# A two-layer transformer with a routed expert layer: the router batch by batch, rotation in pieces, expert blocks rolled

## The diff under test

The router no longer runs after the last step. For batches 0 to 2 it runs in pieces beside the units of the steps that follow each batch's attention (table `ROUTE`); only batch 3 (`ROUTE_LAST`) runs after the last output product. Each expert has its own region of 2048 slots in DRAM, so a batch's slots are known without the counts of later batches and its 8 scatters are issued at once; the whole region array (18176 rows in place of 5888) is cleared beforehand, three pieces in each of twelve steps. After the last batch VectorE works out a table of the row at which each block starts, which the loads and stores read; results go back into the same rows. The inverse root of the router's norm moves from ScalarE to GpSimd.

The rotation of a projected tile (first layer) is issued as three pieces, beside three units that follow each other, in place of one run. The expert blocks are rolled: the last three down products of block j-1 stand between the first up tiles of block j, the next block's transposes come after up tile 5, and the last four splits of a block's weights come in that block itself.

```diff
+SPARE_BLOCKS = BLOCKS - TOPK * T // SLOTS
+SLOT_ROWS = E * T + SPARE_BLOCKS * SLOTS
+CLEAR_WIDTH = KT * S
+CLEARS = range(0, SLOT_ROWS // P * H, CLEAR_WIDTH)
+CLEARS_PER_STEP = 3
...
+TURN_AT, TAKE_AT = 5, 6
...
-                 *spread("norm_rows", 2, (2, 4, 6, 8)), ("rows", 2, 11, 0), ("rows", 2, 19, 1),
+                 *spread("norm_rows", 2, (9, 10, 12, 13)), ("rows", 2, 19, 0), ("rows", 2, 27, 1),
...
+ROUTE = (*spread("route_stats", 0, (15, 16, 18, 19)), ("route_gather", 0, 20), ("route_scale", 0, 22),
+         *spread("route_rows", 1, (0, 1, 2, 3)), ("route_turn", 1, 9, 0), ("route_turn", 1, 11, 1),
+         ("logits", 1, 13), ("route_logits", 1, 14), ("route_exp", 1, 16), ("route_top", 1, 17), ("ranks", 1, 20),
+         ("route_slots", 1, 21), ("scatter", 1, 27))
+ROUTE_LAST = (*spread("route_stats", 0, (15,) * QT), ("route_gather", 0, 15), ("route_scale", 0, 15),
+              *spread("route_rows", 0, (15,) * QT), ("route_turn", 0, 15, 0), ("route_turn", 0, 16, 1),
+              ("logits", 0, 17), ("route_logits", 0, 17), ("route_exp", 0, 17), ("route_top", 0, 17), ("ranks", 0, 18),
+              ("route_slots", 0, 18), ("scatter", 0, 18))
...
+PIECES = 3
...
+def rotations_at(n):
+    return [(which, of, piece) for piece in reversed(range(PIECES))
+            for kind, which, of in EVENTS.get(n - 1 - piece, [])
+            if kind == "project" and which != T_V and layer(of) == 0]
...
-        slot_rows = nc.dram_tensor("slot_rows", (BLOCKS * SLOTS, H), F32).ap()
-        slot_results = nc.dram_tensor("slot_results", (BLOCKS * SLOTS, H), F32).ap()
+        slot_rows = nc.dram_tensor("slot_rows", (SLOT_ROWS, H), F32).ap()
...
+            def clear_rows(chunks):
+                sp.wait_ge(rows_zeroed, 1)
+                for at in chunks:
+                    n = min(CLEAR_WIDTH, cleared_rows.shape[1] - at)
+                    sp.dma_start(cleared_rows[:, at:at + n],
+                                 router_T[:, :, :].rearrange("p k t -> p (k t)")[:, 0:n]).then_inc(rows_cleared, 16)
...
+                    clear_rows(CLEARS[CLEARS_PER_STEP * (step - 3):CLEARS_PER_STEP * (step - 2)])
...
+            def rows_of(j):
+                row = sp.value_load(block_row[0:1, bass.ds(j, 1)], min_val=0, max_val=SLOT_ROWS - SLOTS)
+                return bass.ds(row, SLOTS)
...
-                sp.dma_start(slot_results[bass.ds(j * SLOTS, SLOTS), :].rearrange("(a p) h -> p a h", p=P),
+                sp.dma_start(slot_rows[rows, :].rearrange("(a p) h -> p a h", p=P),
                              result[:, par, :, :]).then_inc(result_stored[par], 16)
...
-            sp.wait_ge(scattered, 16 * TOPK * TILES)
-            load_block(0, 0)
-            load_block(1, 1)
+            sp.wait_ge(rows_known, 1)
+            for b in range(B):
+                sp.wait_ge(scattered[b], 16 * TOPK * QT)
+            for j in range(2):
+                load_block(rows_of(j), j)
             def next_block(j, par):
                 sp.wait_ge(w13_ready, FT * (j - 1))
                 sp.wait_ge(w2_ready, FT * (j - 1))
                 load_expert(j, par)
+                rows, rows_before = rows_of(j), rows_of(j - 2)
                 sp.wait_ge(block_turned, j - 1)
-                load_block(j, par)
-                store_result(j - 2, par)
+                load_block(rows, par)
...
+            def scatter(b):
+                if b == 0:
+                    pool.wait_ge(rows_cleared, 16 * len(CLEARS))
+                pool.wait_ge(slots_ready, TOPK * (b + 1))
+                for tile in range(QT):
+                    for n in range(TOPK):
+                        i = b * QT + tile
+                        pool.indirect_dma_start(out=slot_rows, out_offset=bass.IndirectOffsetOnAxis(
+                            ap=slot_of[n][:, i:i + 1], axis=0), in_=htok[:, tile, :], in_offset=None)\
+                            .then_inc(scattered[b], 16)
+                pool.wait_ge(scattered[b], 16 * TOPK * QT)
...
+                    elif kind == "route_scale":
+                        pool.wait_ge(route_gathered, of + 1)
+                        inverse_root(inv_r[:, tiles_of(of)], square[:, tiles_of(of)], RMS_B_EPS)\
+                            .then_inc(route_scaled, 1)
+                        pool.wait_ge(route_scaled, of + 1)
+                    elif kind == "scatter":
...
+            def route_turn(k, b):
+                pe.wait_ge(route_rows_ready, QT * (b + 1))
+                pe.wait_ge(o_bank_empty, O_NUMBER["route_turn", k, b])
+                for i in range(QT):
+                    mm = pe.transpose(o_bank[:, i * P:(i + 1) * P], htok[:, i, k * P:(k + 1) * P], identity[:, :])
+                mm.then_inc(route_turned, 1)
...
+            def logits(b):
+                pe.wait_ge(o_bank_empty, O_NUMBER["logits", 0, b])
+                for i in range(QT):
+                    for k in range(KT):
+                        mm = pe.matmul(o_bank[:, i * E:(i + 1) * E], router_T[:, k, i * P:(i + 1) * P], gate_w[:, k, :],
+                                       start=(k == 0), stop=(k == KT - 1))
+                mm.then_inc(logits_ready, 1)
...
+            def ranks(b):
+                pe.wait_ge(small_ready, 6)
+                pe.wait_ge(chosen_ready, b + 1)
+                pe.wait_ge(o_bank_empty, O_NUMBER["ranks", 0, b])
+                chosen = chosen_b[:, b * QT * E:(b + 1) * QT * E]
+                pe.matmul(o_bank[:, 0:QT * E], earlier_b[:, :], chosen, start=True, stop=True)
+                pe.matmul(o_bank[:, QT * E:2 * QT * E], ones_b[:, :], chosen, start=True, stop=True)\
+                    .then_inc(ranks_ready, 1)
...
-                    if f == FT - 1 and not last:
+                for f in range(FT):
+                    up(j, par, f)
+                    if f == TURN_AT and not last:
                         turn_block(j + 1, 1 - par)
                     if f >= DOWN_LAG:
-                        down(f - DOWN_LAG)
+                        down(j, par, f - DOWN_LAG)
+                    elif not first:
+                        down(j - 1, 1 - par, f - DOWN_LAG + FT)
...
+            def route_rows(b, tile):
+                i = b * QT + tile
+                if tile == 0:
+                    act.wait_ge(route_scaled, b + 1)
+                    act.wait_ge(rows_turned, KT * (NORM_NUMBER[min(b + 1, B - 1), True] + 1))
+                    if b == B - 1:
+                        act.wait_ge(scattered[b - 1], 16 * TOPK * QT)
+                act.activation(htok[:, tile, :], acc[:, i, :], ACT.Copy, scale=inv_r[:, i:i + 1])\
+                    .then_inc(route_rows_ready, 1)
...
+            def high(j, f):
+                act.wait_ge(product_ready, PRODUCT0 + FT * j + f + 1)
+                act.activation(gated_hi[:, f % N_GATED, :], gated[:, f % N_GATED, :], ACT.Copy)\
+                    .then_inc(gated_high_ready, 1)
...
+            def expert_block(j, par, first=False, last=False):
+                for f in range(FT):
+                    act.wait_ge(up_ready, FT * j + f + 1)
...
+                    if f:
+                        high(j, f - 1)
+                    elif not first:
+                        high(j - 1, FT - 1)
+                    if f == TAKE_AT and not last:
                         take_block(j + 1, 1 - par)
-                    if f >= SPLIT_LAG and not last:
+                    if f < FT - SPLIT_LAG:
+                        split_high(j, par, f + SPLIT_LAG)
+                    elif not last:
                         split_high(j + 1, 1 - par, f - SPLIT_LAG)
...
+                if key[1] and key[0] >= 2:
+                    dve.wait_ge(scattered[key[0] - 2], 16 * TOPK * QT)
...
-                dve.wait_ge(*emptied(X_NUMBER["project", t, step]))
-                dve.tensor_tensor(times_sin[0:D1 // 2, i, :], projected[D1 // 2:D1, i, :],
-                                  sinT[D1 // 2:D1, :], ALU.mult)
-                dve.tensor_tensor(times_sin[D1 // 2:D1, i, :], projected[0:D1 // 2, i, :],
-                                  sinT[0:D1 // 2, :], ALU.mult).then_inc(sin_ready, 1)
-                dve.wait_ge(sin_ready, n + 1)
-                dve.wait_ge(cos_ready, n + 1)
-                if t < T_K and step:
-                    dve.wait_ge(scores_ready, start_of(step - 1) + (t + 1) * GROUP[0])
-                dst = qT[:, t, :] if t < T_K else kT[:, step % 2, :]
-                dve.tensor_tensor(dst, times_cos[:, i, :], times_sin[:, i, :], ALU.add)\
-                    .then_inc(q_ready if t < T_K else k_ready, 1)
+                if piece == 0:
+                    dve.wait_ge(*emptied(X_NUMBER["project", t, step]))
+                    dve.tensor_tensor(times_sin[0:D1 // 2, i, :], projected[D1 // 2:D1, i, :],
+                                      sinT[D1 // 2:D1, :], ALU.mult).then_inc(sin_ready, 1)
+                elif piece == 1:
+                    dve.tensor_tensor(times_sin[D1 // 2:D1, i, :], projected[0:D1 // 2, i, :],
```

(183 more changed lines are left out.)

263 lines of the change are left out of this document (99 added, 164 removed).

## The program it belongs to

```
x = x + LN(attention_A(LN(x)))        # 16 heads of 128, 4 key heads, biases, rotary, causal
x = x + LN(layer_B(LN(x)))
layer_B(u): h = u + attention_B(rms(u))        # 32 heads of 64, 8 key heads, causal
            t = rms(h); probs = softmax(t @ gate_w)            # 8 experts
            topw, topi = top_k(probs, 2); topw = topw / sum(topw)
            out = h + sum over the 2 chosen e of
                  topw_e * ((relu(t @ w1[e]) * (t @ w3[e])) @ w2[e])   # 256 -> 1024 -> 256
```

## Baseline

| | before |
|---|---|
| time, median of 3 (lowest to highest) | 2118.68 us (2111.32 to 2121.69) |
| the profiled execution: its time, its span | 2119.49 us, 2117.6 us |
| TensorE busy in the span | 1850.3 us (87%) |
| VectorE, ScalarE, GpSimd busy | 74%, 61%, 58% |
| chain that ended last: TensorE, VectorE, ScalarE, issue, GpSimd | 64%, 15%, 8%, 7%, 6% |

### One profiled run, no edit

How to read it: one execution, slowest core, us unless ns; L and a number is a source line. 1 busy time by engine, 2 the same in 40 slices (tenths; PEclk the granted TensorE clock), 3 DMA queues, 4 the chain that set the end, 5 groups by cost and what they waited for, 6 DMA issues and landing times.

```text
span 2117.6 us, 38294 instructions
## 1 busy us (share of the span) xinstructions
PE 1850.3 (87%) x12142; PEld 1470.9 (69%) x12142; DVE 1563.4 (74%) x3685; ACT 1300.5 (61%) x3728; POOL 1231.4 (58%) x1299
## 2 busy tenths in 40 slices
PE   5899899989998999999999999999832999999980
PEld 3666676667766767666766666776632999999980
DVE  6888878887887688778778887778551777777756
ACT  3556555655655677777777777777512667666650
POOL 5534533543454887678767876676016655565645
PEclk9999999999999999999999999999955999999995
DMA  5001100110001100000000000000015455555523
GB/s 219 26 26 35 42 26 26 35 41 26 26 26 41 36 26 26 26 26 26 26 26 26 26 26 26 26 26 11 11 53 213 151 203 208 208 193 188 188 78 111
DMA packets 83269, 147.38 MB, mean 70 GB/s; under 512 B 4656, under 2 KB 60464, under 8 KB 82736
## 3 DMA queue, kind: packets, MB, share of 16 engines
q1 hardware_dynamic: 80048, 137.14, 19.1%
q0 software_dynamic: 3072, 8.39, 1.2%
HBM read 127.16 MB, written 18.35 MB: 69 GB/s over the span
## 4 chain that ended last, share of the span: by engine, by line
PE 64%; DVE 15%; ACT 8%; issue 7%; POOL 6%; DMA 0%; ACTq 0%; POOLq 0%; DVEq 0%
PE bank L766 7%; PE bank L776 7%; PE bank L791 7%; PE bank L881 4%; PE bank L883 4%; PE bank L882 4%; PE bank L806 3%; PE bank L807 3%; PE bank L808 3%; PE bank L786 3%; DVE times_sin L1147 2%; PE bank L727 2%; PE bank L728 2%; PE bank L729 2%; PE bank L762 2%
## 5 line engine op out<-in xcount | busy, mean ns | idle before, releaser
L985 ACT ACTIVATE probs<-bank,negmax 128x128 f32<-128x128 f32 (+3 forms) x768 | 413.6, 539 | 289.1 <-DVE negmax L1160 286.8
L1172 DVE TENSOR_SCALAR probs<-probs,rinv 128x128 f32<-128x128 f32 (+3 forms) x768 | 458.6, 597 | 0.1
L996 ACT ACTIVATE probsT<-bank 128x128 f32<-128x128 f32 (+3 forms) x768 | 341.6, 445 | 172.0 <-PE bank L776 170.3
L1160 DVE TENSOR_REDUCE negmax<-bank 128x1 f32<-128x128 f32 (+3 forms) x768 | 363.3, 473 | 102.8 <-PE bank L768 101.3
L776 PE MATMUL bank<-identity,probs 128*128 128x128 f32 x1920 | 342.5, 277 | 23.5 <-ACT probsT L996 14.9
L593 POOL TENSOR_TENSOR times_cos<-projected,cosT 128x512 f32<-128x512 f32 x80 | 121.0, 1513 | 275.9 <-ACT projected L962 275.9
L776 PEld LDWEIGHTS bank<-identity,probs 128*128 128x128 f32 x1920 | 207.4, 141 | 77.3 <-issue 40.2
L881 PE MATMUL bank<-slot_hi,w_hi 128*128 128x256 f32 x736 | 211.1, 287 | 2.0 <-DVE slot_lo L1330 2.0
L883 PE MATMUL bank<-slot_hi,w_lo 128*128 128x256 f32 x736 | 209.3, 284 | 0.0
L882 PE MATMUL bank<-slot_lo,w_hi 128*128 128x256 f32 x736 | 209.3, 284 | 0.0
L579 POOL TENSOR_TENSOR w_lo<-w_qkv,w_hi 128x256 fp32r<-128x256 f32 x192 | 167.3, 871 | 58.2 <-ACT w_hi L930 47.8
(11 more groups left out here) (184 smaller groups left out, 5167.1 us busy)
## 6 DMA issues: line engine op xcount, KB each, us to landing
w_even<-w_in_dram SPq DMA_DIRECT2D x36, 1024.0 KB, 7.1
w_odd<-w_in_dram SPq DMA_DIRECT2D x33, 1024.0 KB, 7.1
w_qkv<-wa_in_dram SPq DMA_DIRECT2D x16, 768.0 KB, 4.4
w_qkv<-wb_in_dram SPq DMA_DIRECT2D x16, 768.0 KB, 4.4
w_o<-oa_in_dram SPq DMA_DIRECT2D x16, 512.0 KB, 3.7
w_o<-ob_in_dram SPq DMA_DIRECT2D x16, 512.0 KB, 3.8
slot_tok<-slot_rows SPq DMA_DIRECT2D x23, 256.0 KB, 9.6
slot_results<-result SPq DMA_DIRECT2D x23, 256.0 KB, 2.2
```

The lines of the kernel that those rows point to most:

```text
L985: act.activation(probs[:, i, 0:w], score_bank[unit % N_SCORE][:, 0:w], ACT.Exp, bias=negmax[:, i:i + 1], accum_out=rowsum[:, i:i + 1]).the ...
L996: act.activation(probsT[:, j % 2, i, 0:q + 1, q * P:(q + 1) * P], turn_bank[unit % N_TURN][:, 0:(q + 1) * P].rearrange("p (k n) -> p k n", ...
L1160: dve.tensor_reduce(negmax[:, i:i + 1], score_bank[unit % N_SCORE][:, 0:(Q_ORDER[unit % QT] + 1) * P], AX_X, ALU.max, negate=True).then_in ...
L1172: dve.tensor_scalar(probs[:, i, 0:w], probs[:, i, 0:w], rinv[:, i:i + 1], None, ALU.mult)\
```

## On the chip

The kernel now needs 2.6% less time.

The kernel after takes 2062.54 us (2062.21 to 2064.53), the one before 2119.41 beside it: ratio 0.974, 95% interval 0.9714 to 0.9767. The forecast of 2063 us is met within a microsecond, but by luck and not by its own terms: two of them were wrong by over 40 us each, in opposite directions.

What follows compares the result with a forecast made beforehand. TensorE was taken to bound the attention and expert blocks, with a serial router chain between them leaving it nearly idle. The sum was 2118.7 - 42 - 9 - 20 + 15, about 2063 us, range 2035 to 2093.

Steps and rivals of the forecast that it cites:

- The rotation: First layer: pieces end a rotation's hold on VectorE through a wait for GpSimd's cosine product, returning 20 us of about 50.
- The rolled blocks: Expert blocks: rolling removes the 9.4 us that TensorE waits at block seams, -9 us.
- The larger clear: Clearing of the slot rows: hidden while DMA runs at a 0.09 share, no time added.
- The way to end slower: Batch routers stall the score pipeline by 30 us a batch, pieces bring nothing: about 2145 us; chance of slower 0.03.
- The routers in the second layer: Three routers beside the second layer's attention: about 7 us of TensorE work and 8 us of stalls, +15 us.
- The router alone: Gap between attention and expert blocks: one batch's router stays, 93 us becomes about 50, -42 us.

## Afterwards

### Why the prediction was right in its sum and wrong in its terms

The main cause of the measured gain is the rotation in pieces: put alone into the kernel before, it took 2059.4 us, against 2123.3 beside it, as much as the whole change. The rolled blocks add 18 us: both together took 2040.8 us. The router batch by batch, the change's largest part, is a net loss of 22 us: it takes 41 us out of the stretch between attention and experts and puts 64 into the second layer. The larger clear cost nothing that can be seen: the first layer took 616.3 us with it and 617.0 with the pieces alone.

That the sum came out is luck. The gains were forecast 42 and 9 us too small, the loss 49 too small. The way to end slower, 30 us of stalls a batch and no gain from the pieces, was also added up wrongly: by the forecast's other terms it gives about 2165 us (2118.7 - 42 - 9 + 7 + 90), not 2145. The routers cost 21 us a batch, and the pieces brought 62.

**The rotation: the right place, the wrong mechanism, a third of the size.** The forecast said that a rotation holds VectorE through a wait for GpSimd's cosine product, and gave 20 us to its removal; it was 62. Two things were missed. First, hardly any such wait stands in the trace (before 50 rotation sums between 100 and 640 us VectorE is idle for 1.7 us in all); instead, operations that overlap with GpSimd's get longer. In before, one rotation's operations on VectorE and the cosine product on GpSimd (start us, us):

```profile
324.47 0.69 DVE L1145 TENSOR_TENSOR times_sin<-projected,sinT 64x512 f32<-64x512 f32 x1 [0.28 <-ACT projected L962]
325.18 1.67 DVE L1147 TENSOR_TENSOR times_sin<-projected,sinT 64x512 f32<-64x512 f32 x1
326.88 1.11 DVE L1154 TENSOR_TENSOR qT<-times_cos,times_sin 128x512 f32<-128x512 f32 x1
```

```profile
324.58 1.72 POOL L593 TENSOR_TENSOR times_cos<-projected,cosT 128x512 f32<-128x512 f32 x1 [17.07 <-ACT projected L962]
326.26 1.19 POOL L579 TENSOR_TENSOR w_lo<-w_qkv,w_hi 128x256 fp32r<-128x256 f32 x1
```

GpSimd's product begins in the middle of VectorE's first and takes 1.72 us; VectorE's second begins right behind and takes 1.67 us in place of 0.69, until 0.55 us after GpSimd is done; the sum then meets GpSimd's next operation and takes 1.11 in place of 0.68. The Trainium skill, "SBUF — State Buffer", section "Who interferes with whom", says that a VectorE instruction with two inputs in SBUF contends with a GpSimd instruction that reads SBUF, and that their shared pair of ports is an exclusive lock. The trace agrees, with 1.67 for 0.69 us. After, two of the pieces of a rotation, in units where GpSimd is idle:

```profile
324.95 0.69 DVE L1261 TENSOR_TENSOR times_sin<-projected,sinT 64x512 f32<-64x512 f32 x1
327.06 0.68 DVE L1269 TENSOR_TENSOR qT<-times_cos,times_sin 128x512 f32<-128x512 f32 x1
```

So most of it is the place and not the cut: with the rotation left whole but issued two units later, the first layer got 54 us shorter; with only its last sum moved, 33; cut in three, 61. The longer operations alone do not explain these three numbers. In before a rotation's three operations take 3.26 us together, with only the sum moved still 3.08, moved whole 2.62, in pieces 2.47. What stands behind the rotation on VectorE may count too. TensorE's longest waits from 100 to 640 us (total, times, longest), before, and with the pieces alone:

```profile
PE bank L806 <- issue: 21.8, 9, 2.7
PE bank L739 <- DVE oT_lo L1177: 12.1, 6, 3.3
PE bank L748 <- DVE oT_lo L1177: 8.8, 13, 0.8
```

```profile
PE bank L758 <- DVE oT_lo L1200: 8.5, 8, 1.8
PE bank L825 <- issue: 4.3, 9, 0.8
```

VectorE's low part of the attention output (`oT_lo`) came late, and the output products (L806, L825), for which the profile names no releaser. How much of the 61 us each of the two ways brings was not tried. Second, a stall costs TensorE twice. In the first layer its idle time fell from 60.7 to 21.6 us, which is 39; the other 23 are busy time, 617.5 to 594.7 us, for the same products: in sixteen equal windows of the layer the granted clock stood at 0.92 to 0.96 in ten of them before, after at 1.00 in all but the first. The forecast named the clock but priced idle time alone, 20 us of about 50.

**The routers in the second layer: +15 forecast, +64 measured.** This is the step that failed. The forecast priced TensorE's own work (about 7 us, measured 0.58 + 0.44 + 1.69 = 2.7 a batch, 8 in all) and gave 8 us to stalls. What the stalls cost is seven times that: TensorE is idle 37 us longer than before (77.3 against 40.1), and its busy time is 27 us longer (813.9 against 786.6), of which the router's own work is 8 and the rest goes with the lower clock, 0.97 over the layer in place of 1.00. Where it is lost shows by steps (from a step's first score product to that of the next, us; added up over the steps named):

| steps of the second layer | before | after | without the first three batches' scatters | without these and their choice |
|---|---|---|---|---|
| 1 to 4, no router beside them | 205.0 | 205.2 | 206.7 | 205.1 |
| 6, 10, 14: a batch's rows, logits, choice | 151.4 | 188.9 | 188.4 | 168.6 |
| 7, 11, 15: its scatters | 153.4 | 178.8 | 157.8 | 156.2 |

Two windows of after as long as a step, about the first batch's choice and about its scatters:

```profile
906.60:958.30 51.70, 43.37 (x283) 31.86 (x282) 37.81 (x122) 30.79 (x93) 36.54 (x48) 0.90 0.08 26
958.30:1010.00 51.70, 44.74 (x299) 34.00 (x298) 35.46 (x93) 33.22 (x101) 36.72 (x36) 0.93 0.14 47
```

TensorE's waits around the first router (906 to 1016 us; total, times, longest) name two places, the output weights and, in two rows, the choice of experts:

```profile
PE bank L875 <- POOL wo_lo L640: 5.5, 1, 5.5
PE bank L835 <- ACT probs L1070: 3.6, 3, 2.7
PE bank L901 <- issue: 3.3, 1, 3.3
```

The chain shows how they come about, first the choice, then the scatters (start us, us, what):

```profile
943.78 0.77 DVE e_topf L1309
944.57 1.19 DVE choice L1312 x2
945.77 1.20 DVE chosen_b L1315
...
948.53 0.60 DVE negmax L1275
...
949.99 0.79 PE bank L835 x2
...
951.55 0.43 PE bank L796
...
968.51 1.08 POOL slot_rows L698
...
977.71 0.96 POOL slot_rows L698
...
986.81 0.72 POOL wo_lo L640
...
990.02 0.73 POOL wo_lo L640
990.80 0.58 PE bank L875
991.38 0.21 PE bank L876
...
997.84 0.12 PE bank L876
```

From 942 to 948.4 VectorE does the choice in one run, the row maximum waits behind it, TensorE idles 3.3 us for the ranks and 2.7 for the next score bank, and projections then take 0.43 us each where they take 0.23 later. From 968.5 to 978.7 GpSimd issues eight scatters, then catches up with its splits; the last low part of the output weights ends at 990.75, TensorE waits 5.5 us for it and goes on at 0.21 us a product, where 0.12 is usual. The granted clock is 0.52 from 950 to 954 us, behind the first stop, and 0.58 from 990.8 to 995.5, behind the second: mostly the lower of its two levels, 1.2 and 2.4 GHz.

By runs that leave parts out, the 64 us are in near thirds: without the first three batches' scatters the layer took 870.9 us in place of 891.1 (20). TensorE's waits for the output weights' low part (16.3 us in three stops) are then gone, and the gain lies in the steps 7, 11 and 15 of the table. Without what lies between their logits and the scatters too, it took 846.3 (25 more), and that gain lies mostly in the steps 6, 10 and 14. The rest of 20 over the layer's 826.7 is their norm, transposes and logits and the moved norm of the next batch. Of these 8 are TensorE's work; how the other 12 split was not tried.

**The router alone: -42 forecast, -41.4 measured.** Router 21.5 us where 23 was said, 10 for the scatters, and 29 from the first scatter to the first up product where 27 was said; that the first block's rows would queue behind the weights was right, 10.55 us in place of 2.71.

**The rolled blocks: -9 forecast, -18 measured.** The reason was right: TensorE has no idle time in the steady blocks of after. The term was the wait of 9.4 us for the low part at the block seams, and that row understates a stop where products overlap. It counts from the end of the last product, which is 0.28 us long, though the next would have started 0.12 us behind it. At one seam of before:

```profile
1666.70 0.28 PE L899 MATMUL bank<-w_hi,gated_lo 128*128 128x256 f32 x1
1667.41 0.36 PE L895 MATMUL bank<-w_hi,gated_hi 128*128 128x256 f32 x1 [0.43 <-DVE gated_lo L1354]
1667.60 0.28 PE L897 MATMUL bank<-w_lo,gated_hi 128*128 128x256 f32 x1
...
1668.08 0.28 PE L899 MATMUL bank<-w_hi,gated_lo 128*128 128x256 f32 x1
1668.30 0.35 PE L881 MATMUL bank<-slot_hi,w_hi 128*128 128x256 f32 x1
```

Start to start it is 0.71 in place of 0.12: 0.59 lost where the row says 0.43, and twice about 0.1 more at the restarts (0.19 and 0.22). That is 0.76 at this seam; if the 22 are alike, an estimate of 16.7 of the 17.9 us. The weight loads show more of it than the products (window; busy us of PE, then PEld):

```profile
1640.00:2050.00 410.00, 400.58 (x3278) 394.31 (x3278) 293.95 (x532) 282.00 (x751) 240.84 (x242) 1.00 0.52 182
```

They are idle 15.7 us, the products 9.4. The Trainium skill, "Perfetto Trace Analysis", section "Identifying the Most-Contended Engine", calls the busy share of matmuls no good measure of how close a kernel is to roofline, because pipelined ones look smaller in the trace, and points to the weight loads' busy share. The trace agrees, with 15.7 against 9.4 of the 17.9.

### What to carry to other kernels

Work moved off a stretch where one engine runs alone is not free beside a stage whose bounding engine is already 96% busy (191 of 200 us): here each batch's router cost 21 us beside the second layer and would have cost about 14 of the stretch at the end. Price it by what the in-order engines beside it do late, not by the work of the bounding engine, and add the clock that a stop costs afterwards. Before cutting an operation into pieces, try moving it whole: here two units later gave 54 of 61 us. A total that agrees says little; cut both traces at the same stage bounds and compare term by term.

### What the runs showed of the hardware

- VectorE's operations of a few elements get longer beside GpSimd too: two of the router's 128x32 steps, 0.19 us each at the end, where GpSimd does nothing, took 0.75 (`e_topf`) and 1.20 us (`chosen_b`) beside GpSimd's copies and splits for the first batch.
- A stop of about 5.5 us on TensorE was followed by some 4 us of products at 0.21 us in place of 0.12; two of 3.3 and 2.7 us with two short products between them by projections at 0.43 in place of 0.23, at a granted clock of 0.52 from 950 to 954 us.
- A scatter's last rows landed after 5.58 us while weights moved at 400 GB/s, against 2.40 us in the kernel before, where the weights had already come.
